# Expert slots: the first weight matrix of each slot is fetched by SyncE from HBM instead of being copied by VectorE

## What was changed

The address regions of the experts in `routed` are made 8,192 rows each, so that a slot's row address shifted right by 13 is its expert's number. SyncE, which already reads that address to load the slot's rows, now also fetches the expert's first matrix (256 KB) from HBM into one of four buffers. The first matrices are no longer loaded to SBUF ahead of the slots; the biases still are, and VectorE copies only a slot's bias (128 x 4). `up` waits for the fetch, ScalarE for the bias copy.

```diff
-REGION = TILES * P + P
+LOG_REGION = 13
+REGION = 2 ** LOG_REGION
+ZERO_AT = (E - 1) * REGION + TILES * P + P
...
-        w1_s = arena[:, w1_at:w2_at].rearrange("p (e n) -> p e n", e=E)
+        b1_s = arena[:, w1_at:w2_at].rearrange("p (e n) -> p e n", e=E)
...
-        w1_now = sb("w1_now", [P, 2, HID + HC])
+        w1_now = sb("w1_now", [P, 4, HID])
+        b1_now = sb("b1_now", [P, 2, HC])
...
             for e in range(E):
-                sp.dma_start(w1_s[:, e, 0:HID], w1[e]).then_inc(s_wbig, 16)
                 sp.dma_start(w2_s[:, e, :, :], w2[e].rearrange("(c p) d -> p c d", p=P)).then_inc(s_wbig, 16)
...
             def load_slot(i, u):
                 s = i * 4 + u
-                row = sp.value_load(table[0:1, ds(s, 1)], min_val=0, max_val=E * REGION)
+                row = sp.value_load(table[0:1, ds(s, 1)], min_val=0, max_val=ZERO_AT)
                 if exists(s - 4, SLOTS):
                     sp.wait_ge(s_xt, s - 3)
                     sp.wait_ge(s_dest, s - 3)
                 sp.dma_start(xin[:, u, :], routed[ds(row, P), :]).then_inc(s_xin[u], 16)
+                if exists(s - 4, SLOTS):
+                    sp.wait_ge(s_up, s - 3)
+                sp.dma_start(w1_now[:, u, :], w1[ds(nc.s_assert_within(row >> LOG_REGION, 0, E - 1), 1), :, :].rearrange("a p n -> p (a n)")).then_inc(s_w1[u], 16)
...
             def hidden(n, u):
                 act.wait_ge(s_up, n + 1)
+                act.wait_ge(s_bias, n + 1)
...
-            def expert_weights(n):
+            def expert_bias(n):
 
                 e = dve.value_load(table[0:1, P + n:P + n + 1], min_val=0, max_val=E - 1)
-                nc.vector.tensor_copy(w1_now[:, n % 2, :], w1_s[:, ds(e, 1), :].rearrange("p a b -> p (a b)")).then_inc(s_w1, 1)
+                nc.vector.tensor_copy(b1_now[:, n % 2, :], b1_s[:, ds(e, 1), :].rearrange("p a b -> p (a b)")).then_inc(s_bias, 1)
                 return e
...
             def up(n):
                 pe.wait_ge(s_xTc, n + 1)
-                pe.wait_ge(s_w1, n + 1)
+                pe.wait_ge(s_w1[n % 4], 16 * (n // 4 + 1))
                 if n >= 2:
                     pe.wait_ge(s_hid, (n - 1) * HC)
                 for c in range(HC):
-                    last = pe.matmul(bank[2 + n % 2][:, c * P:(c + 1) * P], w1_now[:, n % 2, c * P:(c + 1) * P], xT[:, n % 2, :],
+                    last = pe.matmul(bank[2 + n % 2][:, c * P:(c + 1) * P], w1_now[:, n % 4, c * P:(c + 1) * P], xT[:, n % 2, :],
                                      start=True, stop=True)
                 last.then_inc(s_up, 1)
```

More of the change, by code:

```diff
@@ L42 @@
 EPS = 1e-5
-REGION = TILES * P + P
+LOG_REGION = 13
+REGION = 2 ** LOG_REGION
+ZERO_AT = (E - 1) * REGION + TILES * P + P
+assert REGION >= TILES * P + 2 * P
 PAIRS = 2 * TILES * P
@@ L137, in program @@
         w1_at = KEPT * CH * D
-        w2_at = w1_at + E * (HID + HC)
-        arena = sb("arena", [P, w2_at + E * HID])
+        w2_at = w1_at + E * HC
+        arena = sb("arena", [P, max(w2_at + E * HID, RING * CH * D)])
         xring = arena[:, 0:RING * CH * D].rearrange("p (r n) -> p r n", r=RING)
-        w1_s = arena[:, w1_at:w2_at].rearrange("p (e n) -> p e n", e=E)
+        b1_s = arena[:, w1_at:w2_at].rearrange("p (e n) -> p e n", e=E)
         w2_s = arena[:, w2_at:w2_at + E * HID].rearrange("p (e c d) -> p e c d", e=E, c=HC)
@@ L255, in program @@
         s_dest = sem("s_dest")
-        s_xt, s_xTc, s_w1, s_up, s_hid, s_down, s_y = (sem(n) for n in ("s_xt", "s_xTc", "s_w1", "s_up", "s_hid", "s_down", "s_y"))
+        s_xt, s_xTc, s_bias, s_up, s_hid, s_down, s_y = (sem(n) for n in ("s_xt", "s_xTc", "s_bias", "s_up", "s_hid", "s_down", "s_y"))
+        s_w1 = [sem(f"s_w1_{u}") for u in range(4)]
         s_hn2, s_hb = sem("s_hn2"), sem("s_hb")
@@ L330, in _ @@
             sp.wait_ge(s_zrow, 2)
-            sp.dma_start(routed[E * REGION:E * REGION + P, :], zrow[:, :]).then_inc(s_ztile, 16)
+            sp.dma_start(routed[ZERO_AT:ZERO_AT + P, :], zrow[:, :]).then_inc(s_ztile, 16)
             sp.wait_ge(s_cnt, 2)
             for e in range(E):
-                end = sp.value_load(rowend[0:1, e:e + 1], min_val=0, max_val=E * REGION - P)
+                end = sp.value_load(rowend[0:1, e:e + 1], min_val=0, max_val=(E - 1) * REGION + TILES * P)
                 sp.dma_start(routed[ds(end, P), :], zrow[:, :]).then_inc(s_pad, 16)
@@ L522, in hidden @@
                     nc.scalar.activation(hid[:, u % 2, c, :], bank[2 + u % 2][:, c * P:(c + 1) * P], ACT.Gelu_apprx_tanh,
-                                         bias=w1_now[:, u % 2, HID + c:HID + c + 1]).then_inc(s_hid, 1)
+                                         bias=b1_now[:, u % 2, c:c + 1]).then_inc(s_hid, 1)
             def slot(i, u):
@@ L786, in step @@
                     select(1)
-                    nc.vector.tensor_copy(w1_s[:, :, HID:HID + HC], b1_cols[:, :].rearrange("p (e c) -> p e c", c=HC))
+                    nc.vector.tensor_copy(b1_s[:, :, :], b1_cols[:, :].rearrange("p (e c) -> p e c", c=HC))
                 if here(s + 1):
@@ L831, in _ @@
             seq(nc.vector.tensor_reduce(slot_e[:, :], passed[:, 0:E - 1], AX_X, ALU.add))
-            seq(nc.vector.tensor_scalar(slot_row[:, :], slot_row[:, :], cst[:, C_BASE:C_BASE + 1], -float(E * REGION),
+            seq(nc.vector.tensor_scalar(slot_row[:, :], slot_row[:, :], cst[:, C_BASE:C_BASE + 1], -float(ZERO_AT),
                                         ALU.add, ALU.add))
@@ L836, in _ @@
             seq(nc.vector.tensor_tensor(slot_row[:, :], slot_row[:, :], slot_in[:, :], ALU.mult))
-            nc.vector.tensor_scalar(slot_cols[:, 0:1], slot_row[:, :], float(E * REGION), None, ALU.add).then_inc(s_tab, 1)
+            nc.vector.tensor_scalar(slot_cols[:, 0:1], slot_row[:, :], float(ZERO_AT), None, ALU.add).then_inc(s_tab, 1)
             nc.vector.tensor_copy(slot_cols[:, 1:2], slot_e[:, :]).then_inc(s_tab, 1)
@@ L840, in _ @@
             nc.vector.tensor_copy(table[:, :], ps_y[0:1, 0:2 * P]).then_inc(s_tabT, 1)
-            def expert_weights(n):
+            def expert_bias(n):
                 e = dve.value_load(table[0:1, P + n:P + n + 1], min_val=0, max_val=E - 1)
-                nc.vector.tensor_copy(w1_now[:, n % 2, :], w1_s[:, ds(e, 1), :].rearrange("p a b -> p (a b)")).then_inc(s_w1, 1)
+                nc.vector.tensor_copy(b1_now[:, n % 2, :], b1_s[:, ds(e, 1), :].rearrange("p a b -> p (a b)")).then_inc(s_bias, 1)
                 return e
-            dve.wait_ge(s_wbig, 16 * (2 * E + 3))
+            dve.wait_ge(s_wbig, 16 * (E + 3))
             dve.wait_ge(s_tabT, 1)
-            expert = [expert_weights(0), expert_weights(1)]
+            expert = [expert_bias(0), expert_bias(1)]
             dve.wait_ge(s_e2, 1)
@@ L873, in _ @@
                     dve.wait_ge(s_hid, (s + 1) * HC)
-                    expert.append(expert_weights(s + 2))
+                    expert.append(expert_bias(s + 2))
                 if s < TILES:
@@ L1100, in _ @@
             last.then_inc(s_tab, 1)
-            pe.wait_ge(s_wbig, 16 * (2 * E + 3))
+            pe.wait_ge(s_wbig, 16 * (E + 3))
             pe.wait_ge(s_tabT, 1)
@@ L1169 @@
     out = nc.dram_tensor("out", (B, T, D), F32, kind="ExternalOutput").ap()
-    routed = nc.dram_tensor("routed", (E * REGION + P, XW), F32, kind="Internal").ap()
+    routed = nc.dram_tensor("routed", (E * REGION, XW), F32, kind="Internal").ap()
     pairs = nc.dram_tensor("pairs", (PAIRS, D), F32, kind="Internal").ap()
```

## The program it belongs to

```python
h = top16_tokens_of_each_128_block(x, tok_W)            # (128, 256, 128) -> (128, 32, 128)
h = h + attn(layernorm(h))                               # retention, 8 heads of 16
# then the mixture of experts: E = 8, hidden 512, the 2 best experts of each token
xn = layer_norm(layernorm(h), ln_g, ln_b)
probs = softmax(xn @ Wg);  top_p, top_i = top_k(probs, 2);  conf = top_p / top_p.sum()
hid = gelu(xn @ W1[e] + b1[e]);  o[e] = hid @ W2[e] + b2[e]   # W1[e]: 128 x 512, W2[e]: 512 x 128
out = layer_norm(layernorm(h) + sum_k conf[k] * o[top_i[k]], out_g, out_b)
h = h + out
```

## Baseline

| what | value |
|---|---|
| median of 3 runs (lowest, highest) | 450.29 us (447.81, 461.18) |
| the profiled execution's own time, and its span | 453.5 us, 451.7 us |
| granted TensorE clock, mean of the span | 0.823 |
| busy share: TensorE, VectorE, ScalarE, GpSimd | 74%, 60%, 46%, 40% |
| DMA over the span | 45.42 MB, mean 101 GB/s; best slice 427 GB/s |
| `up`, 8 matmul instructions a slot (L1119) | x568, busy 78.7 us |
| `lower`, 8 a slot (L1128) | x568, busy 76.0 us |
| weight copy by VectorE (L845), 128x516 | x71, busy 30.8 us, mean 433 ns |
| row load `xin` (L348), 64.5 KB | x71, 1.9 us from issue to landing |

### Profiler output for the unedited kernel

One profiled execution on the slowest core, in us unless ns is written; L12 is line 12 of the kernel. 1 busy time (PEld: TensorE's weight loads), 2 busy tenths in 40 slices (PEclk: granted clock), 3 DMA queues, 4 the chain that ended last, 5 costly groups with the idle time before them and its releaser, 6 DMA issues.

```text
span 451.7 us, 14522 instructions
## 1 busy us (share of the span) xinstructions
PE 334.7 (74%) x4889; PEld 285.6 (63%) x4889; DVE 268.8 (60%) x1407; ACT 210.0 (46%) x574; POOL 180.4 (40%) x188
## 2 busy tenths in 40 slices
PE   0979787587967879586432199999999999955570
PEld 0979565365665667466321199999999999941120
DVE  2986898148667696485756135555545555414984
ACT  1212242225444264233220177777777777732662
POOL 0006700007442625426467225455555555541322
PEclk9999995857688597786555579999999999996967
DMA  6999405902100101001012212222222222209222
GB/s 239 427 381 424 178 7 144 298 4 55 43 28 25 41 20 43 28 26 43 26 47 78 70 36 67 68 66 70 62 71 64 71 66 71 67 10 339 80 70 70
DMA packets 35840, 45.42 MB, mean 101 GB/s; under 512 B 6029, under 2 KB 29745, under 8 KB 33856
## 3 DMA queue, kind: packets, MB, share of 16 engines
q1 hardware_dynamic: 30432, 34.03, 22.8%
q0 software_dynamic: 5344, 10.53, 7.3%
HBM read 33.43 MB, written 11.57 MB: 100 GB/s over the span
## 4 chain that ended last, share of the span: by engine, by line
PE 57%; issue 12%; DVE 11%; DMA 7%; POOL 6%; ACT 4%; SPq 1%; DVEq 1%; POOLq 0%; ACTq 0%
PE bank L1119 15%; PE pscore L1128 13%; PE bank L1008 7%; POOL routed L383 4%; DMA arena<-x 3%; PE pscore L1023 3%; PE bank L1016 3%; PE bank L942 2%; PE bank L1111 2%; DVE stats L638 2%; PE pscore L969 1%; PE pscore L1036 1%; DMA hsel<-x,index 1%; PE pscore L1039 1%; PE bank L986 1%
## 5 line engine op out<-in xcount | busy, mean ns | idle before, releaser
L397 POOL DMA_INDIRECT pairs<-yslot,dest x71 | 74.0, 1043 | 77.5 <-DVE dest L871 73.1
L522 ACT ACTIVATE hid<-bank,w_now 128x128 f32<-128x128 f32 x284 | 81.0, 368 | 32.7 <-PE bank L1119 32.7
L383 POOL DMA_INDIRECT routed<-xrow,pos x64 | 64.1, 1001 | 68.2 <-DVE pos L723 50.8
L1119 PE MATMUL bank<-xT,w_now 128*128 128x128 f32 x568 | 78.7, 283 | 1.4 <-ACT hid L522 0.6
L1128 PE MATMUL pscore<-arena,hid 128*128 x568 | 76.0, 277 | 0.4 <-ACT hid L522 0.4
L1119 PEld LDWEIGHTS bank<-xT,w_now 128*128 128x128 f32 x568 | 70.7, 196 | 4.8 <-issue 3.5
L1128 PEld LDWEIGHTS pscore<-arena,hid 128*128 128x128 f32 x568 | 70.0, 194 | 0.6 <-issue 0.6
L372 POOL DMA_INDIRECT hsel<-x,index x32 | 30.7, 959 | 88.6 <-DVE index L633 79.4
L845 DVE COPY w_now<-arena 128x516 f32 x71 | 30.8, 433 | 45.9 <-issue 39.8
L604 DVE CUSTOM_DVE_ANT_0 arena<-arena,tokw 128x128 f32<-128x128 f32 x192 | 41.4, 285 | 8.7 <-DMA tokw<-L_tok_W 4.6
L1008 PE MATMUL bank<-values,prob 32*32 32x16 f32 x2048 | 30.2, 201 | 21.3 <-issue 19.0
(11 more groups left out here) (163 smaller groups left out, 569.9 us busy)
## 6 DMA issues: line engine op xcount, KB each, us to landing
arena<-x SPq DMA_DIRECT2D x15, 1024.0 KB, 12.6
xin<-routed SPq DMA_DIRECT2D x71, 64.5 KB, 1.9
arena<-L_ffn_W SPq DMA_DIRECT2D x16, 256.0 KB, 6.0
arena<-pairs SPq DMA_DIRECT2D x8, 512.0 KB, 7.8
out<-gateT SPq DMA_DIRECT2D x8, 256.0 KB, 2.3
pairs<-yslot,dest POOLq DMA_INDIRECT x71
routed<-xrow,pos POOLq DMA_INDIRECT x64, 2.4
arena<-x SPq DMA_DIRECT2D x1, 768.0 KB, 5.4
```

What stands on the lines that cost most here:

```text
L383: nc.gpsimd.indirect_dma_start(out=routed, out_offset=bass.IndirectOffsetOnAxis(ap=pos[:, g % 2, n:n + 1], axis=0), in_=xrow[:, g % 2, cho ...
L397: nc.gpsimd.indirect_dma_start(out=pairs, out_offset=bass.IndirectOffsetOnAxis(ap=dest[:, u:u + 1], axis=0), in_=yslot[:, u, :], in_offset ...
L522: nc.scalar.activation(hid[:, u % 2, c, :], bank[2 + u % 2][:, c * P:(c + 1) * P], ACT.Gelu_apprx_tanh, bias=w1_now[:, u % 2, HID + c:HID ...
L1119: last = pe.matmul(bank[2 + n % 2][:, c * P:(c + 1) * P], w1_now[:, n % 2, c * P:(c + 1) * P], xT[:, n % 2, :], start=True, stop=True)
```

## Forecast, written ahead of the run

The prediction took TensorE to bound the slot stage, busy 79.6 of 80 us, with slots staying at 1.95 us. Its sum was 450.3 + 0.8 (first slot's later start) - 2 (lighter early load) = 449 us, range 443 to 459.

## Timing with the edit

Run time went up by 4.4%.

| | before | after |
|---|---|---|
| median (lowest, highest) | 449.05 us (447.03, 461.18), 4 runs | 467.92 us (465.70, 471.04), 4 runs |
| profiled execution's own time, span | 453.5 us, 451.7 us | 465.7 us, 463.9 us |
| ratio after / before | | 1.0441, 95% interval 1.0334 to 1.0548 |

The change makes the kernel slower by 4.4%.

A forecast was written before the change was run, and what follows sets the result against it.

The forecast's parts named there:

- TensorE is the bound before the change and VectorE's weight copy is off the path: Slot stage: TensorE busy 79.6 of 80 us, VectorE half idle, so dropping the 433 ns weight copy should give nothing.
- the slots would stay at 1.95 us: Steady slots: 80 us over 41 slots gives 1.95 us each, forecast unchanged.
- SyncE's work in a slot would be 1.32 us of old work, 0.34 for the issue of the fetch and 0.15 for its address: SyncE in each slot: 1.32 + 0.34 + 0.15 = 1.81 us, under 1.95; the 0.15 was an estimate of 0.1 to 0.2.
- the fetch has 5.8 us and lands in 3, so it is hidden: Each slot's 256 KB fetch: some three slots, 5.8 us, to land; about 3 us needed and hidden.
- The edges: Outside the steady slots: first slot's later start plus 0.5 to 1 us, lighter load ahead minus 0 to 4 us.
- The 2 us for the lighter early load: Ahead of the slots, from 72 us on: 2 MB fewer loaded, minus 0 to 4 us, say 2.
- The rival that SyncE's extra work would pace the slots at 2.2 us and give 468 us: SyncE's extra work nearer 0.9 us than 0.5 a slot: 18 us more, 468 us; slower by over 2% given 0.17.

## Afterwards

### Why the prediction was wrong

Forecast were 449 us and no change within 2%, range 443 to 459. Measured were 467.9 us against 449.05, ratio 1.044 (1.033 to 1.055).

**The cause.** SyncE now issues the fetch of a slot's first matrix in the same queue as the load of a slot's 128 rows (the row load), and the rows then come too late for TensorE, in two ways. SyncE's own work grows to 2.0 us in a slot and about 0.5 us more at each turn of its four-slot loop, so 2.12 us, over TensorE's 1.95; and the row load is served behind a 256 KB fetch. From the first row load to the last the slots took 156.2 us instead of 138.1, which is 18.1 of the 18.9 us. With eight row buffers instead of four and the loop written out, and all else as changed, the kernel took 450.9 us, ratio 1.005 (1.000 to 1.010), and TensorE was busy 80.0 of 80 us; with eight row buffers and the loop kept, 458.7 us; with the loop written out and four buffers, 467.6 us. With 8 KB fetches in place of 256 KB, and so without the second hold, SyncE's work alone kept the kernel at 465.2 us. Both parts have to go.

**That TensorE is the bound before the change and VectorE's weight copy is off the path: right.** With the fetch left out after the fourth slot the copy stays small, and the kernel took 450.4 us, ratio 1.005 (1.002 to 1.008) to the one before. Taking 0.26 us a slot from a half-idle VectorE gave nothing. That the slots would stay at 1.95 us did not hold, for the reason that follows.

**That SyncE's work in a slot would be 1.32 us of old work, 0.34 for the issue of the fetch and 0.15 for its address, 1.81 us in all and under TensorE's 1.95: this is the step that failed, in two of its terms.** The fetch costs 0.71 us in a slot, not 0.49: 0.33 for the issue, as forecast, and 0.38 for the wait, the shift, the assertion and the address, where 0.15 was an estimate. And 1.32, the period less SyncE's waits, was too low: in the changed kernel's chain 2.00 - 0.71 = 1.29 us of old work stand in a slot inside the loop, and the loop's turn adds 0.5 / 4 = 0.12. So 1.29 + 0.71 + 0.12 = 2.12. The kernel with 8 KB fetches took 2.20 us a slot; nine of its 71 fetch issues took 0.6 to 1.03 us instead of 0.33, which is another 0.06 us a slot. With a margin of 0.14 us a slot between 1.81 and 1.95, an unmeasured term of that size should have opened the range to the slow side.

**That the fetch has 5.8 us and lands in 3, so it is hidden: right that it is hidden, and beside the point.** `up` began 4.7 us after the issue of its fetch in the median, and 4.0 us at least; the landing took 2.8 us in the median, and no wait of TensorE for the matrix shows in the trace. What was put at nothing is the transfer that shares the queue. The row load had little to spare: issued 0.2 us after the cast that frees its buffer and landed in 1.9 us, it was used by TensorE's transpose 3.0 us after issue, and where it lands too late another 0.8 us passes from the transpose to the `up` behind it. After the change it went out 0.88 us after that cast and landed in 2.1 us in the median, 3.9 at worst. That this second hold is real shows where the fetch addresses were fixed in the program: SyncE waited again in 32 slots and the time was still 461.6 us, ratio 1.028 (1.015 to 1.041), while 8 KB fetches with those same fixed addresses brought the ratio to 1.004 (0.998 to 1.010).

The Trainium skill, "DMA: Bandwidth & Descriptors", section "Queues, rings and completion order", states that on each DMA engine the descriptors of an issuing engine's row are consumed in ring order. By that rule a row load stands behind the fetch issued ahead of it, and the traces agree: with the loop written out and 256 KB fetches the last packet of the rows ended on average 2.68 us after issue where the fetch was 1.0 to 1.2 us ahead, and 1.69 us where it was 1.7 to 2.3 us ahead; with 8 KB fetches it ended after 1.5 us at any distance.

**The edges.** The first `up` came 5.1 us after the first row load instead of 4.0, as forecast (0.5 to 1 us). The 2 us for the lighter early load did not show: the profile after began its slots 5.8 us sooner, but the profile before was of an execution 4 us above its median, and the kernel with no fetch after the fourth slot, which also has the lighter load, was not faster than the one before. With the load put back as well, four executions spread from 449.6 to 463.6 us and decide nothing.

**The rival that SyncE's extra work would pace the slots at 2.2 us and give 468 us: it came out.** A slowdown of over 2% was given a chance of 0.17. The pace and the time were right, and in part by luck: they came from 0.71 us of extra work on a base of 1.41, with some longer issues and late rows on top, not from 0.9 on 1.32.

### What to carry to other kernels

An engine that only issues DMAs has a budget too: count its register steps, gaps and loop turns from the chain of waits, not only its issue time, before giving it one more transfer in each step, and compare with the bound engine's period. Then look at every other transfer in that queue: a big prefetch that is itself early can make a small, just-in-time load behind it late, and the first cure is a longer lead for the small load (more buffers): here it gave 9 us of the 19 with the loop kept, and a faster issuer gave 8 us more only on top of it. When two holds stand side by side, removing one gives a part of the loss or nothing; only removing both gives it back.

### What the runs showed that was not expected

- Writing out the loop of the issuing engine gave nothing: the kernel took 467.6 us against 467.9, SyncE waited again for 10.3 us of 80, and the row loads' landing went from 2.1 to 2.9 us, since they were issued closer behind a fetch.
- Single DMA issues of SyncE took far longer than 0.33 us: 1.40 us at 310.01 us in the changed kernel, and up to 1.03 us in the one with 8 KB fetches, so not only for the bytes. Their cause was not tested.
- At 204 GB/s, three times the traffic of before, TensorE kept full granted clock (1.00, its 2.4 GHz level) and had no gap, in the kernel with eight row buffers and the loop written out.
